# A four-layer RWKV block with a routed expert layer: the small products of the layers in three fp32r passes, and a new order of work on every engine

**Trace summary.** The page is one execution under the profiler, slowest core; times in us unless marked ns, Lnnn a source line. Parts: engine busy times, 40 slices in busy tenths (PEclk is TensorE's granted clock), DMA queues, the critical chain, the costliest instruction groups (busy, mean ns, idle before and its releaser), DMA issues. The chain is left out here.

```text
span 3344.8 us, 45764 instructions
## 1 busy us (share of the span) xinstructions
PE 3131.8 (94%) x16384; PEld 2371.3 (71%) x16384; DVE 2848.7 (85%) x5091; ACT 1618.7 (48%) x1846; POOL 175.5 (5%) x119
## 2 busy tenths in 40 slices
PE   2899999999999999999999999999999999968779
PEld 1676777777777777777777777777777777746456
DVE  7999999998888898889888888898888888645556
ACT  1444534444555545554545555455554445434254
POOL 1001001000000000000000000000000000000000
PEclk8999999999999999999999999999999999989899
DMA  2000000001100000001000000011000000043544
GB/s 77 7 19 25 25 13 25 25 19 44 42 25 25 25 25 25 25 28 63 19 19 25 25 25 25 25 53 38 25 25 25 19 19 19 19 143 121 183 135 138
DMA packets 116098, 141.30 MB, mean 42 GB/s; under 512 B 4400, under 2 KB 111280, under 8 KB 112944
## 3 DMA queue, kind: packets, MB, share of 16 engines
q1 hardware_dynamic: 116016, 140.14, 12.8%
HBM read 89.80 MB, written 50.33 MB: 42 GB/s over the span
## 5 line engine op out<-in xcount | busy, mean ns | idle before, releaser
L283 PE MATMUL pair<-wcv_w,kf 128*128 128x256 f32 x4096 | 905.1, 379 | 3.7 <-ACT kf L382 3.7
L283 PEld LDWEIGHTS pair<-wcv_w,kf 128*128 128x128 f32 x4096 | 773.2, 190 | 133.4 <-issue 34.1
L275 PE MATMUL pair<-xk_hi,wck_w_hi 128*128 128x512 f32 x1024 | 411.5, 402 | 5.3 <-DVE xk_lo L598 5.3
L275 PE MATMUL pair<-xk_hi,wck_w_lo 128*128 128x512 f32 x1024 | 399.4, 390 | 0.0
L275 PE MATMUL pair<-xk_lo,wck_w_hi 128*128 128x512 f32 x1024 | 399.4, 390 | 0.0
L283 PE MATMUL pair<-wo_w,rw 128*128 128x256 f32 x1024 | 259.3, 411 | 64.7 <-DVE rw L641 64.7
L371 ACT ACTIVATE h<-pair,par 128x512 f32<-128x512 f32 x256 | 185.1, 774 | 265.2 <-PE pair L293 259.7
L415 ACT ACTIVATE th<-pair 128x1024 f32<-128x1024 f32 x64 | 65.5, 1023 | 499.7 <-PE pair L266 499.7
L398 ACT ACTIVATE v_sb<-pair 128x1024 f32<-128x1024 f32 x64 | 65.5, 1023 | 471.7 <-PE pair L266 471.7
L283 PEld LDWEIGHTS pair<-wo_w,rw 128*128 128x128 f32 x1024 | 211.7, 208 | 105.9 <-issue 71.1
L382 ACT ACTIVATE kf<-kf 128x1024 f32<-128x1024 f32 x256 | 271.1, 1059 | 8.1
(11 more groups left out here) (104 smaller groups left out, 4831.5 us busy)
## 6 DMA issues: line engine op xcount, KB each, us to landing
x_mem<-x SPq DMA_DIRECT2D x64, 512.0 KB, 2.9
x<-x_mem SPq DMA_DIRECT2D x48, 512.0 KB, 3.9
ring<-w_in SPq DMA_DIRECT2D x16, 1024.0 KB, 4.9
x<-x_in SPq DMA_DIRECT2D x16, 512.0 KB, 3.9
xa<-x_mem SPq DMA_DIRECT2D x16, 512.0 KB, 4.0
inner<-x_in SPq DMA_DIRECT2D x16, 512.0 KB, 5.5
x_mem<-xa SPq DMA_DIRECT2D x16, 512.0 KB, 6.2
ring<-x_mem SPq DMA_DIRECT2D x16, 512.0 KB, 4.2
```

The source lines that it names most:

```text
L275: last = pe.matmul(pair[:, j, :], w[a][:, cb, m * P:(m + 1) * P], inp[b][:, cb, :], start=cb == 0 and a + b == 0, stop=cb == CB - 1 and (a ...
L283: last = pe.matmul(pair[:, t // 2, (t % 2) * C:(t % 2 + 1) * C], inp[:, b, t * P:(t + 1) * P], w[:, b, :], start=b == 0, stop=b == nb - 1)
```

**Timings so far.**

| | before |
|---|---|
| time, median of 3 runs | 3347.53 us |
| time of the profiled execution | 3346.58 us |
| its span | 3344.8 us |
| TensorE busy | 3131.8 us (94%) |
| VectorE busy | 2848.7 us (85%) |
| ScalarE busy | 1618.7 us (48%) |
| GpSimd busy | 175.5 us (5%) |
| DMA, mean over the span | 42 GB/s |

**Reference program.**

```python
x = layernorm(layernorm_plain(x0), ln0_w, ln0_b)          # x0: 16 sequences, 512 tokens, 256 channels
for l in range(4):
    h = layernorm(x, ln1_w[l], ln1_b[l]); hh = time_shift(h)
    xk, xv, xr = (h * tm + hh * (1 - tm) for tm in (tmk[l], tmv[l], tmr[l]))
    k, v, sr = xk @ Wk[l].T, xv @ Wv[l].T, sigmoid(xr @ Wr[l].T)
    x = x + (sr * wkv(time_decay[l], time_first[l], k, v)) @ Wo[l].T
    h = layernorm(x, ln2_w[l], ln2_b[l]); hh = time_shift(h)
    xk, xr = (h * cm + hh * (1 - cm) for cm in (cmk[l], cmr[l]))
    kf = square(relu(xk @ Wck[l].T))                       # 256 -> 1024
    x = x + sigmoid(xr @ Wcr[l].T) * (kf @ Wcv[l].T)       # 1024 -> 256
x1 = x0 + x
out = x1 + experts(layernorm_plain(x1))                    # 32 experts in 4 sets, routed in groups of 32 tokens
# wkv, token by token: out = (e1*aa + e2*v) / (e1*bb + e2), with e1 = exp(pp-qq), e2 = exp(u+k-qq),
# qq = max(pp, u+k); then pp, aa, bb decay and take up k and v
```

**Patch.** The products k, v, r, output and gate become three fp32r passes, as the product into 1024 channels already was: each operand gets a high half on ScalarE and a low half on VectorE, inputs in every step and weights once a layer, staged through one raw buffer. The wkv output is one quotient, (y*v + aa) / (y + bb) with y = exp(min(y0 + u, 40)), in place of the form with tanh. The two norms' scaling and the bounds of the exponents move from VectorE to ScalarE. The double normalisation of the input becomes one, with the variance formula joined. The work of a step is spread over more steps (LEAD is 5, SLOTS 6), and the order on every engine is new.

```diff
-SLOTS = 5
+SLOTS = 6
+LEAD = 5
+
+TOP = 40.0
...
+            def token_major_split(pair, inp, w, nb):
+
+                for t in range(TT):
+                    for cb in range(nb):
+                        for a, b in PASSES:
+                            last = pe.matmul(pair[:, t // 2, (t % 2) * C:(t % 2 + 1) * C], inp[b][:, cb, t * P:(t + 1) * P],
+                                             w[a][:, cb, :], start=cb == 0 and a + b == 0,
+                                             stop=cb == nb - 1 and (a, b) == PASSES[-1])
+                return last
...
+            def step(i, first, l=0, s=None):
+                n = i - 2
+                if inside(n):
+                    pe.wait_ge(rw_lo, n + 1)
+                    freed(pe, (th2_ready, n - 2), (x_mid, n - 1))
+                    pe.wait_ge(o_w_split, n // SEQS + 1)
+                    token_major_split(pairs[2], rw, o_w, CB).then_inc(wo_done, 1)
+                n = i - 1
+                if inside(n):
+                    pe.wait_ge(v_lo, n + 1)
+                    freed(pe, (relu3, n - 2), (relu1, n - 2), (th_ready, n - 1), (v_copied, n - 1))
+                    pe.wait_ge(v_w_split, n // SEQS + 1)
+                    channel_major_split(pairs[1], v_w, v_x, (0, 1)).then_inc(v_done, 1)
+                n = i - 3
+                if inside(n):
+                    pe.wait_ge(r2_lo, n + 1)
+                    freed(pe, (x_mid, n + 1), (th2_ready, n - 1))
+                    pe.wait_ge(cr_w_split, n // SEQS + 1)
+                    token_major_split(pairs[2], xr2, cr_w, CB).then_inc(cr_done, 1)
+                    pe.wait_ge(squared0, n + 1)
+                    pe.wait_ge(squared1, n + 1)
+                    pe.wait_ge(squared2, n + 1)
+                    pe.wait_ge(squared3, n + 1)
+                    freed(pe, (relu2, n), (gated2, n - 1))
+                    pe.wait_ge(cv_w_loaded, 16 * (n // SEQS) + 16)
+                    token_major(pairs[3], kf, cv_w, FB, (0,))
+                n = i - 1
+                if inside(n):
+                    pe.wait_ge(r_lo, n + 1)
+                    freed(pe, (v_copied, n), (relu3, n - 2), (relu1, n - 2), (th_ready, n - 1))
+                    pe.wait_ge(r_w_split, n // SEQS + 1)
+                    channel_major_split(pairs[1], r_w, r_x, (0, 1)).then_inc(r_done, 1)
+                n = i - 2
+                if inside(n):
+                    pe.wait_ge(xn2, n + 1)
+                    freed(pe, (y_ready, n + 1), (relu0, n - 1), (h1_ready, n + 1), (h2_ready, n - 1))
+                    transposes(pairs[0], xd2).then_inc(tr2, 1)
+                n = i - 3
+                if inside(n):
+                    token_major(pairs[3], kf, cv_w, FB, (1,))
+                    token_major(pairs[3], kf, cv_w, FB, (2,))
+                n = i
+                if inside(n):
+                    pe.wait_ge(xn1, n + 1)
+                    freed(pe, (h2_ready, n - 2), (y_ready, n - 1), (relu0, n - 3), (h1_ready, n - 1))
+                    transposes(pairs[0], xd1).then_inc(tr1, 1)
+                n = i - 3
+                if inside(n):
+                    token_major(pairs[3], kf, cv_w, FB, (3,)).then_inc(cv_done, 1)
+                n = i - 2
+                if inside(n):
+                    pe.wait_ge(k2_lo, n + 1)
+                    freed(pe, (h1_ready, n + 2), (h2_ready, n), (y_ready, n + 1), (relu0, n - 1))
+                    pe.wait_ge(ck_w_split, n // SEQS + 1)
+                    channel_major_split(pairs[0], ck_w, xk2, (0, 1)).then_inc(ck_done0, 1)
+                    freed(pe, (th_ready, n + 1), (v_copied, n + 1), (relu3, n - 1), (relu1, n - 1))
+                    channel_major_split(pairs[1], ck_w, xk2, (2, 3)).then_inc(ck_done1, 1)
+                    freed(pe, (gated2, n - 1), (relu2, n - 1))
+                    channel_major_split(pairs[3], ck_w, xk2, (4, 5)).then_inc(ck_done2, 1)
+                    freed(pe, (relu1, n), (th_ready, n + 1), (v_copied, n + 1), (relu3, n - 1))
+                    channel_major_split(pairs[1], ck_w, xk2, (6, 7)).then_inc(ck_done3, 1)
+                n = i
+                if inside(n):
+                    pe.wait_ge(k_lo, n + 1)
+                    freed(pe, (relu0, n - 2), (h1_ready, n), (h2_ready, n - 2), (y_ready, n - 1))
+                    pe.wait_ge(k_w_split, n // SEQS + 1)
+                    channel_major_split(pairs[0], k_w, k_x, (0, 1)).then_inc(k_done, 1)
...
+            def weights_high(w, raw, loaded, high, used, l):
+                act.wait_ge(loaded, 16 * l + 16)
                 if later(l):
-                    act.wait_ge(ck_done, 4 * SEQS * l)
-                act.activation(flat(wck_w[0]), flat(wck_raw), ACT.Identity).then_inc(ck_hi, 1)
-
-            def step(i, first, wide=None):
-                now, prev, nxt = inside(i), inside(i - 1), inside(i + 1)
-                if wide is not None:
-                    wck_high(wide)
-                if now:
-                    act.wait_ge(v_done, i + 1)
-                    if prev:
-                        act.wait_ge(rw_ready, i)
+                    act.wait_ge(used, SEQS * l)
+                act.activation(flat(w[0]), raw, ACT.Identity).then_inc(high, 1)
...
+                    act.activation(k_x[0][:], raw_a[:], ACT.Identity).then_inc(k_hi, 1)
...
+                    act.wait_ge(y_ready, n + 1)
+                    if later(n):
+                        act.wait_ge(bb_ready, n)
+                    for cb in range(CB):
+                        last = act.activation(e2b[:, cb, :], y[:, cb, :], ACT.Relu, bias=col(DECAY, n, cb), scale=-1.0)
+                    last.then_inc(fall_arg, 1)
+                    if later(n):
+                        act.wait_ge(aa_ready, n)
+                    for cb in range(CB):
+                        last = act.activation(e1b[:, cb, :], y[:, cb, :], ACT.Relu, bias=layer_col(decay, n, cb))
+                    last.then_inc(rise_arg, 1)
+                    act.wait_ge(fall_arg, n + 1)
+                    act.activation(e2b[:], e2b[:], ACT.Exp, scale=-1.0).then_inc(e2b_ready, 1)
+                    act.wait_ge(rise_arg, n + 1)
+                    act.activation(e1b[:], e1b[:], ACT.Exp, scale=-1.0).then_inc(e1b_ready, 1)
+                n = i - 2
+                if inside(n):
+                    if later(n):
+                        act.wait_ge(r2_lo, n)
+                    held_act(2, scale2, n + 1)
+                    rows = flat(xd2).rearrange("p (t c) -> p t c", t=TT)
+                    for t in range(TT):
+                        last = act.activation(rows[:, t, :], slot(n)[:, t, :], ACT.Identity,
+                                              bias=shift2[:, t:t + 1], scale=rstd2[:, t:t + 1])
+                    last.then_inc(xn2, 1)
+                n = i - 1
+                if inside(n):
+                    for cb in range(CB):
+                        last = act.activation(y[:, cb, :], y[:, cb, :], ACT.Relu, bias=col(FIRST, n, cb), scale=-1.0)
+                    last.then_inc(first_arg, 1)
+                if opening(i + 1, first):
+                    first_scale(i + 1)
+                if s == 2:
+                    weights_high(ck_w, raw_ck, ck_w_loaded, ck_w_high, ck_done3, l)
+                n = i - 2
+                if inside(n):
+                    act.wait_ge(tr2, n + 1)
+                    if later(n):
+                        act.wait_ge(r2_mixed, n)
+                    for cb in range(CB):
+                        last = act.activation(h2[:, cb, 1:], pairs[0][:, cb, :], ACT.Identity,
+                                              bias=col(LN2B, n, cb), scale=col(LN2W, n, cb))
+                    last.then_inc(h2_ready, 1)
+                n = i - 1
+                if inside(n):
+                    act.wait_ge(first_arg, n + 1)
+                    act.activation(y[:], y[:], ACT.Exp, bias=top[:], scale=-1.0).then_inc(first_ready, 1)
+                    act.wait_ge(r_done, n + 1)
+                    if later(n):
+                        act.wait_ge(gated, n)
+                    act.activation(th[:], pairs[1][:], ACT.Tanh, scale=0.5).then_inc(th_ready, 1)
+                n = i
+                if inside(n):
+                    if later(n):
+                        act.wait_ge(r_mixed, n)
+                    held_act(1, scale1, n + 1)
+                    rows = flat(xd1).rearrange("p (t c) -> p t c", t=TT)
+                    for t in range(TT):
+                        last = act.activation(rows[:, t, :], slot(n)[:, t, :], ACT.Identity,
+                                              bias=shift1[:, t:t + 1], scale=rstd1[:, t:t + 1])
+                    last.then_inc(xn1, 1)
+                n = i - 2
+                if inside(n):
+                    act.wait_ge(k2_mixed, n + 1)
+                    if later(n):
+                        act.wait_ge(ck_done3, n)
+                    act.activation(xk2[0][:], raw_a[:], ACT.Identity).then_inc(k2_hi, 1)
+                n = i - 3
```

(245 more changed lines are left out.)

622 lines of the change are left out of this document (301 added, 321 removed).

**Outcome.** New time over old: 0.9248, so faster.

The kernel after takes 3095.07 us (median of 4 runs, 3093.99 to 3097.03) against 3346.97 us of the kernel before on the same chip: 251.9 us less, a ratio of 0.9248 with a 95% interval of 0.9232 to 0.9264. It is faster, and by more than was forecast: 3190 us with a range down to 3130.

What follows compares the result with a forecast made beforehand. TensorE was taken to bound the steady layers and VectorE the first: 104 us and 69 us saved, about 20 us added, so 3347 - 153, near 3192 us. Predicted 3190 us, range 3130 to 3270.

Steps and rivals of the forecast that it cites:

- TensorE paces the later layers: Steady layers: TensorE sets the pace, a step lasting 43.67 us with no gap, TensorE busy 699.38 of 700 us.
- k at 2.77 us: Projection k: about 3.45 us before, 2.77 as 12 passes; for k, v and r 2.0 us less in a step.
- output and gate at 2.9 to 3.1 us: Output and gate products: 3.45 us each before, 2.9 to 3.1 as 24 passes of 256 columns, 0.9 us less for both.
- TensorE's time of a step, put at 40.7 us: Steady layers: with the shorter products TensorE needs about 40.7 us a step.
- the 0.8 us of waits: Steady layers: allowance for waits with fixed orders, 0.8 us a step, giving a step of 41.5 us.
- the 104 us put down for 48 steps: Steady layers: 48 steps at 41.5 us instead of 43.67 us save 104 us.
- the first layer's step, put at 44 us: First layer, VectorE-paced: one normalisation goes, one moves to ScalarE; a step from 48.3 to 44 us.
- The 69 us put down for 16 steps: First layer: 16 steps at 44 us instead of 48.3 us save 69 us.
- the 20 us added for one more stage: Pipeline fill and drain for one more stage, and weight splits at each layer: about 20 us of added cost.
- VectorE's time, put at 37.6 us a step: Steady layers: VectorE loses about six full tiles, gains five low halves at 1.20 us; 38.6 us becomes about 37.6.
- ScalarE's, at about 36: Steady layers: ScalarE gains casts, normalisations and bounds, 13 us on top of 22.7 a step, staying below TensorE.
- The way to the other side: Output and gate: 256-column passes cost as much as 512-column ones, 5.5 us each, about 3430 us; slower given 0.13.

**Why the time fell by more than the prediction.**

**The main cause.** In the 48 steps of the later layers TensorE was busy without a gap, so its own time set theirs, and the three fp32r passes made that time smaller: k, v and r from about 3.43 to about 2.7 us each, the output and gate products from about 3.45 to 2.87 us. A step fell from 43.74 to 40.54 us, and the 48 steps together from 2097.9 to 1946.2 us: 152 of the 252 us. Two runs show it from both sides: with these five products put back to fp32 and everything else as after, a later step took 43.70 us and the kernel 3275.06 us; with the passes alone in the old kernel, no operand split and no other work moved, a later step took 40.72 us and the kernel 3179.44 us. Away from a change of layer the old and the new order gave the same step with the passes, 40.45 and 40.47 us. The new order as such gave nothing that these runs can tell in the later layers; whether the old order, and the shorter pipeline, would have carried the halves too was not tried.

**What made it possible.** The passes need halves, and five more low halves cost VectorE 6.1 us a step. VectorE was already busy for 38.6 of 43.74 us. That the step could fall all the same is due to what left VectorE: the scaling of the two norms (137.2 us and 38.4 us for its two forms over 64 steps, 2.7 us a step, where it ran on VectorE again), the bounds of the exponents (56.5 and 56.2 us over 64 steps, 1.8 us) and two full-tile operations of the quotient (2.4 us; by their rows, this part was not tried by itself). With the norms and bounds back on VectorE, and the passes kept, a later step took 43.12 us and the kernel 3293.82 us: of the 252 us only 54 were left. What had to make room for the halves went to ScalarE, which had time free (22.5 us of a 43.74 us step, then 34.8 of 40.54).

**The first layer.** There VectorE set the pace: 48.74 us a step before, 41.97 us after, 92 us over its 15 steps. Joining the double normalisation alone, in the old kernel, gave 44.72 us a step and 3283.84 us. TensorE's passes do the rest only in company: with fp32 products in the new kernel the first layer stayed at 43.70 us with TensorE busy for 600.00 of 600 us, and with the passes alone in the old kernel it stayed at 47.78 us.

Point by point, as the prediction had it:

- That TensorE paces the later layers, and that three passes cost less than one fp32 product, was right; k at 2.77 us was measured at 2.72, output and gate at 2.9 to 3.1 us were measured at 2.87. TensorE's time of a step, put at 40.7 us, came out at 40.5.
- The step that failed first is the 0.8 us of waits allowed on top of that, for engines that are nearly full and run in fixed order. Measured: 0.8 us of TensorE's waits in 600 us, nothing a step; in the later layers of the kernel before it was 0.6 us in 1400. With the 0.2 us above, 41.5 us became 40.54, and the 104 us put down for 48 steps became 152.
- The second is the first layer's step, put at 44 us without a sum behind it. It took 41.97 us: VectorE's busy time went from 582.70 / 600 x 48.74 = 47.3 us to 594.56 / 600 x 41.97 = 41.6 us, and its idle time from 1.4 to 0.4 us. The 69 us put down for 16 steps became 92 us over the 15 steps that there are from the first copy of v to the sixteenth.
- The third is the 20 us added for one more stage of the pipeline and for weight splits at each layer. Measured: 5 us more behind the last sequence, but 13 us less before the first, 8 us less in all; with the input's normalisation joined in the old kernel, the first copy of v already came 8 us earlier. The 48 later steps, with the changes of layer in them, gained 152 us, where 48 times 3.20 would be 154.
- VectorE's time, put at 37.6 us a step, came out at 38.1, and ScalarE's, at about 36, came out at 34.8. Neither set the pace of the later layers.
- The way to the other side, 256-column passes as dear as 512-column ones because of their weight loads, did not occur: 0.120 against 0.227 us.
- Two slips of adding do not matter here: 3347 - 153 is 3194 us, not 3192, and a step of 45.8 us gives about 3400 us by the same sum, or 3440 with the 0.8 us of waits, not 3430.

All three misses have one sign: each put down too much time, and they add to 99 us (48, 23 and 28), which puts the time below the range. That one part of the pace was known to 0.2 us did not help where the terms around it were guesses.

What the Trainium skill's page FP8 and Floating Point Precision (TensorE Precision Notes) says, that a true fp32 product goes through the array in four passes, comes near this trace: the k product, four matmuls of 512 columns in 3.43 us, is 0.858 us for each, 3.8 of the 0.227 us that one fp32r pass takes.

**What to carry to other kernels.**

Where an engine is busy without a gap, the saving of a step is the saving of that engine's own time, as long as no other engine fills up, and an allowance for waits needs a wait in the trace to stand on. Before work is split for one engine, add up what the split costs the others: here the halves would have filled VectorE and left 54 of 252 us, had norms and bounds not gone to ScalarE, which had half its time free. Look at stages apart: the first layer had another limit than the rest, and one joined normalisation there was worth 64 us by itself.

**What the runs showed of the hardware.**

A 256-column fp32r pass starts 0.120 us after the one before, little over half of the 0.227 us of a 512-column one, though each brings a weight load of its own with a mean of 191 ns in the trace: the records of the loads last longer than the distance of the passes, so they overlap, and they did not make the shorter pass as dear as the longer one.

```profile
1510.85 0.19 PEld L318 LDWEIGHTS pair<-o_w_hi,rw_lo 128*128 128x128 f32 x1
1510.97 0.19 PEld L318 LDWEIGHTS pair<-o_w_lo,rw_hi 128*128 128x128 f32 x1
```

By the Trainium skill's page TensorE: Matmul & The Clock Gate (Wait — 56ns, not 53.3ns?), back-to-back matmuls start N / 2.4 GHz plus about 2.5 ns apart, by estimate 0.216 us for 512 columns and 0.109 us for 256; the fp32r passes here need 11 ns more in both sizes, and the measurement decides.

The granted clock of TensorE in the first layer, a mean over its two levels of 1.2 and 2.4 GHz, was 0.96 of full speed in the kernel before, 0.96 with the passes alone, 0.93 where norms and bounds were put back on VectorE, and 1.00 in the kernel after. In the kernel before, TensorE stood for 2.86 us of a step, waiting for VectorE, and then ran for the most part at the lower level (0.54 and 0.60 of full speed over two stretches of 2 us): the output product that followed took 5.38 us, where it takes 3.61 at full clock.

```profile
467.52 5.38 PE L283 MATMUL pair<-wo_w,rw 128*128 128x256 f32 x16 [2.86 <-DVE rw L641]
```

```profile
466.00:468.00 2.00, 0.48 (x2) 0.49 (x3) 2.00 (x4) 1.97 (x3) 0.44 (x1) 1.00 0.00 0
468.00:470.00 2.00, 2.00 (x6) 1.54 (x6) 1.99 (x6) 0.63 (x1) 0.00 (x0) 0.54 0.00 0
470.00:472.00 2.00, 2.00 (x7) 1.67 (x6) 1.94 (x2) 0.00 (x0) 0.00 (x0) 0.60 0.00 0
```

VectorE was the fuller engine in the first three of these runs (at least 580.92 of 600), and in the kernel before it was idle for only 1.4 us of a first-layer step. So there was little that a full clock could have given back; that it costs nothing there was not tried.
